# Layer 1 of four graph layers: adjacency first, as a turned float32 product, then the weight

### What is the reference?

```python
# layer 1: three graph convolutions
def gcn(x, adj, W, b):
    support = jnp.einsum('bnf,fh->bnh', x, W)
    return jnp.einsum('bnm,bmh->bnh', adj, support) + b
x = relu(gcn(x, adj, W1, b1)); x = relu(gcn(x, adj, W2, b2)); out = gcn(x, adj, W3, b3)

# layer 3
q, k = jnp.split(x @ W_qk.T, 2, axis=-1)          # 64 columns each
scores = jnp.einsum('bnd,bmd->bnm', q, k) / 8
w = softmax(jnp.sum(scores * adj, axis=-1, keepdims=True), axis=1)
out = w * (x @ W_v.T)
```

### Which lines change?

In layer 1 the product with the adjacency comes first: `turned(k)` multiplies the rows (stationary, a 128 x 128 chunk at a time) with the turned adjacency (moving, 128 columns), both in plain float32, four products. Its result lies in PSUM with features on the partitions, and is split into `featT`. `support(k)` then multiplies it with the weight (12 products of 512 columns, as before); the bias is added in PSUM by VectorE, and ScalarE writes the Relu to SBUF as plain float32 rows, which the next `turned` reads. `adjT` becomes one float32 tile with no high and low parts. In layer 3 queries and keys are copied together as float32, and one float32 product of 64 columns takes the place of the two `float32r` products. Layers 2 and 3 use other slots of `featT` (`late(p)` is `p + 2`) and other PSUM banks.

```diff
-        adjT = sb("adjT", [P, PAIRS, 2, P], F32R)
+        adjT = sb("adjT", [P, PAIRS, P])
...
+        more_x = sb("more_x", [P, 2, D])
+        hidden_x = [t[:, i] for t in (row_scratch, more_x) for i in range(2)]
...
-            def turn1(q):
-                pe.wait_ge(s_norm[0], q + 1)
...
-                turn(feat_ps[q % IN_FLIGHT], xs[:, q, :]).then_inc(s["turn1_mm"], 1)
+            def turned(k):
+
+                x = xs[:, slot_pair(k), :] if slot_step(k) == 0 else hidden_x[k % IN_FLIGHT]
+                if slot_step(k) == 0:
+                    pe.wait_ge(s_norm[0], slot_pair(k) + 1)
+                else:
+                    pe.wait_ge(s["relu"], hidden_count(k - IN_FLIGHT))
+                if k < 2:
+                    pe.wait_ge(s["adjT"], 1)
+                    for part in ("edge_i", "y2_hi", "y2_lo"):
+                        pe.wait_ge(s[part], PAIRS)
+                else:
+                    pe.wait_ge(s["z_lo"], k - 1)
+                for c in range(C):
+                    cols = slice(c * P, (c + 1) * P)
+                    last = mm(turned_ps[k % 2][:, cols], x[:, cols], adjT[:, slot_pair(k), :], start=True, stop=True)
+                last.then_inc(s["z_mm"], 1)
...
-            def aggregate(k):
-                pe.wait_ge(s["node_hi"], k + 1)
-                pe.wait_ge(s["node_lo"], k + 1)
-                q = slot_pair(k)
-                pe.wait_ge(s["adjT_lo"], 1)
-                mix(feat_ps[q % IN_FLIGHT], adjT[:, q], nodes[k % 3]).then_inc(s["gcn_mm"], 1)
-
-            def turn_hidden(k):
-
-                pe.wait_ge(s["hidden"], hidden_count(k))
-                turn(feat_ps[slot_pair(k) % IN_FLIGHT], row_scratch[:, k % 2, :]).then_inc(s["turn_hidden_mm"], 1)
...
-                mm(dst, adjT[:, p, H, :], k3[:, p % 2], start=True, stop=False)
-                mm(dst[:, 0, :], adjT[:, p, L, :], k3[:, p % 2, H], start=False, stop=True).then_inc(s["nbr3_mm"], 1)
+                mm(nbr3_ps(p), adjT[:, p, :], qk3[:, p % 2, 1], start=True, stop=True).then_inc(s["nbr3_mm"], 1)
...
             mix_hop1(PAIRS - 2)
+            turned(1)
             turn_trans(PAIRS - 1)
             support(0)
+            mix_hop1(PAIRS - 1)
             mix_hop0(PAIRS - 2)
-            mix_hop1(PAIRS - 1)
-            turn1(2)
+            turned(2)
             support(1)
             mix_hop0(PAIRS - 1)
-            turn1(3)
-            aggregate(0)
-            for k in range(2, SLOTS):
+            for k in range(2, SLOTS - 1):
+                turned(k + 1)
                 support(k)
-                if slot_step(k - 2) < GCN_STEPS - 1:
-                    turn_hidden(k - 2)
-                elif turned_after(k) is not None:
-                    turn1(turned_after(k))
-                if k == SLOTS - 2:
-                    turn2(0)
-                    turn2(1)
-                aggregate(k - 1)
                 for group in setup_after.get(k, ()):
                     setup(group)
+                if k in TURN2_SLOTS:
+                    turn2(TURN2_SLOTS.index(k))
             query(0, 0)
-            aggregate(SLOTS - 1)
+            support(SLOTS - 1)
...
+            def turned_high(k):
+                wait(act, s["support_mm"], k - 1)
+                high(feat(k % 2, H), chunks(turned_ps[k % 2]), s["z_mm"], k + 1, s["z_hi"])
...
+            def hidden_relu(k):
+
+                act.wait_ge(s["hidden"], hidden_count(k))
+                nc.scalar.activation(hidden_x[k % IN_FLIGHT], support_ps[k % 2], ACT.Relu).then_inc(s["relu"], 1)
...
+            def turned_low(k):
+                low(feat(k % 2, L), chunks(turned_ps[k % 2]), feat(k % 2, H), s["z_hi"], k + 1, s["z_lo"])
...
             def hidden(k):
 
-                dve.wait_ge(s["gcn_mm"], k + 1)
-                ve.tensor_tensor(row_scratch[:, k % 2, :], feat_ps[slot_pair(k) % IN_FLIGHT], bias_gcn[slot_step(k)][:],
-                                 ALU.add).then_inc(s["hidden"], 1)
-
-            def hidden_low(k):
-                q = slot_pair(k)
-                dve.wait_ge(s["feat_hi"], k + IN_FLIGHT + 1)
-                ve.scalar_tensor_tensor(out=feat(q, L), in0=chunks(feat_ps[q % IN_FLIGHT]), scalar=0.0,
-                                        in1=feat(q, H).bitcast(F32), op0=ALU.max, op1=ALU.subtract) \
-                    .then_inc(s["feat_lo"], 1)
+                dve.wait_ge(s["support_mm"], k + 1)
+                ve.tensor_tensor(support_ps[k % 2], support_ps[k % 2], bias_gcn[slot_step(k)][:], ALU.add) \
+                    .then_inc(s["hidden"], 1)
```

More of the change, by code:

```diff
@@ L113, in build @@
         blocksT = [sb(f"blocksT{i}", [P, 2, P], F32R) for i in range(2)]
-        prod3 = sb("prod3", [P, 2, 2, N])
-        q3 = sb("q3", [P, 2, E3])
-        k3 = sb("k3", [P, 2, 2, E3], F32R)
+        prod3 = sb("prod3", [P, 2, N])
+        qk3 = sb("qk3", [P, 2, 2, E3])
         cols = sb("cols", [P, 640])
@@ L162, in y2_sources @@
             return tuple((ps[:, 0:LEAD], slice(cols.start, cols.start + LEAD)) for ps, cols in second_y2_parts)
-        support_ps, feat_ps, setup_ps = [bank[1], bank[7]], [bank[6], bank[0], bank[2], bank[4]], [bank[3], bank[5]]
-        q2_ps, scores_ps, mix_ps, value_ps = [bank[1], bank[7]], bank[5:7], [bank[0], bank[4]], [bank[2], bank[4]]
-        x3T_ps, weight3_ps, value3_ps, rest3_ps = bank[3], bank[5:7], [bank[0], bank[4]], [bank[1], bank[7], bank[2]]
+        turned_ps, support_ps, setup_ps = bank[0:2], bank[6:8], [bank[3], bank[5]]
+        q2_ps, scores_ps, mix_ps, value_ps = [bank[2], bank[6]], [bank[5], bank[7]], [bank[0], bank[4]], [bank[1], bank[4]]
+        x3T_ps, weight3_ps, value3_ps, rest3_ps = bank[3], [bank[5], bank[7]], [bank[0], bank[4]], [bank[2], bank[6], bank[1]]
         FIRST3 = (D + 2 * E3) // 2
@@ L173, in x2T_ps, with late @@
             return bank[5] if p == 1 else bank[3]
+        def late(p):
+            return p + 2
         def scores_of(p):
@@ L183, in nbr3_ps @@
         def nbr3_ps(p):
-            return weight3_ps[p % 2][:, 0:P].rearrange("p (a n) -> p a n", a=2)
+            return weight3_ps[p % 2][:, 0:E3]
         def w3_bc_ps(p):
@@ L203, in build @@
             alpha0 den0 inv0 trans0 trans0T_mm trans0T_hi trans0T_lo hop1_mm y1_hi y1_lo hop_mm hop_bias
-            adjT_loaded adjT_hi adjT_lo
-            turn1_mm x1_bias feat_hi feat_lo support_mm node_hi node_lo gcn_mm hidden turn_hidden_mm
+            adjT_loaded adjT
+            x1_bias z_mm z_hi z_lo support_mm hidden relu
             x2T_mm x2T_hi x2T_lo x2_bias q2T_mm q2T_hi q2T_lo value_mm value_hi value_lo row_sum2 rowbias2 scores_mm
             scores2 exp2 attn2 inv2 probs2 probsT_mm probsT_hi probsT_lo mix_mm
-            x3T_mm x3T_hi x3T_lo rest3_mm q3 k3_hi k3_lo nbr3_mm w3 diag3 w3_bc_mm value3_mm
+            x3T_mm x3T_hi x3T_lo rest3_mm qk3 nbr3_mm w3 diag3 w3_bc_mm value3_mm
             neg3 exp3_all exp3 inv3 gate3 norm_rest
@@ L250, in build @@
         M_SLOT, V3_SLOT, V2_SLOT = 16, 18, 20
+        TURN2_SLOTS = (SLOTS - 5, SLOTS - 4)
         setup_after = {M_SLOT - 2: (ROW_WEIGHTS,), M_SLOT - 1: (CONST2,),
@@ L274, in hidden_count, with support_read @@
             return k // GROUP_SLOTS * (GROUP_SLOTS - IN_FLIGHT) + k % GROUP_SLOTS + 1
-        def turned_after(k):
-            return slot_pair(k + 2) if k + 2 < SLOTS and slot_step(k + 2) == 0 else None
+        def support_read(k):
+            if slot_step(k) == GCN_STEPS - 1:
+                return s_sum[1], slot_pair(k) + 1
+            return s["relu"], hidden_count(k)
         block = ctx.enter_context(nc.Block())
@@ L365, in _ @@
                 nc.gpsimd.memset(b[:], 0.0)
-            nc.gpsimd.memset(adjT[:].bitcast(F32), 0.0).then_inc(s["pool_const"], 1)
+            nc.gpsimd.memset(adjT[:], 0.0).then_inc(s["pool_const"], 1)
             def low_chunk(m, c):
@@ L391, in _, with residual_bias @@
             pool.wait_ge(s["bias_loaded"], 16 * 4)
-            def residual_bias(p, used, bias, done):
-                pool.wait_ge(used, p + 1)
+            def residual_bias(p, used, count, bias, done):
+                pool.wait_ge(used, count)
                 nc.gpsimd.tensor_tensor(xs[:, p, :], xs[:, p, :], bias[:], ALU.add).then_inc(done, 1)
@@ L405, in _ @@
                 if slot_step(k) == 0:
-                    residual_bias(slot_pair(k), s["turn1_mm"], bias_gcn3, s["x1_bias"])
+                    residual_bias(slot_pair(k), s["z_mm"], k + 1, bias_gcn3, s["x1_bias"])
                 if slot_step(k) == GCN_STEPS - 1:
@@ L409, in _ @@
             for p in range(PAIRS):
-                residual_bias(p, s["row_sum2"], bias_v2, s["x2_bias"])
+                residual_bias(p, s["row_sum2"], p + 1, bias_v2, s["x2_bias"])
                 if p >= 2:
@@ L552, in mix_hop0, with support @@
                 mix(hop0_ps[p % 2], blocksT[p % 2], nodes[2], start=False).then_inc(s["hop_mm"], 1)
-            def turn1(q):
-                pe.wait_ge(s_norm[0], q + 1)
-                if q < IN_FLIGHT:
```

(161 more changed lines are left out.)

49 lines of the change are left out of this document (7 added, 42 removed).

### Where does the old version spend its time?

One profiled execution on the slowest core, in us unless ns is written; L12 is line 12 of the kernel. 1 busy time (PEld: TensorE's weight loads), 2 busy tenths in 40 slices (PEclk: granted clock), 3 DMA queues, 4 the chain that ended last, 5 costly groups with the idle time before them and its releaser, 6 DMA issues.

```text
span 305.2 us, 4764 instructions; the slowest of 8 cores (304.6 to 305.3 us)
## 1 busy us (share of the span) xinstructions
PE 293.6 (96%) x1654; PEld 252.9 (83%) x1654; DVE 217.3 (71%) x611; ACT 133.3 (44%) x296; POOL 86.7 (28%) x94
## 2 busy tenths in 40 slices
PE   6999999999999999999999999999999999999990
PEld 4687888888877888888878888898989898999990
DVE  4756758866776675787893434688788878698775
ACT  3484235433453545336522235445333434346543
POOL 3153022202403039734740026514103031311111
PEclk9999999999999999999999999999999999999997
DMA  7997682304004000505404000000000000000113
GB/s 170 319 323 254 176 235 77 89 16 137 1 2 136 2 3 0 137 0 140 140 14 125 0 1 2 0 0 2 0 2 1 0 2 0 2 1 37 70 48 125
DMA packets 13140, 21.30 MB, mean 70 GB/s; under 512 B 2359, under 2 KB 3127, under 8 KB 13116
## 3 DMA queue, kind: packets, MB, share of 16 engines
q1 hardware_dynamic: 12960, 20.85, 23.5%
q10 hardware_dynamic: 156, 0.14, 0.1%
HBM read 18.89 MB, written 2.10 MB: 69 GB/s over the span
## 4 chain that ended last, share of the span: by engine, by line
PE 87%; DVE 5%; DMA 3%; SPq 1%; ACT 1%; issue 1%; DVEq 0%
PE bank L435 53%; PE bank L454 11%; PE bank L669 7%; PE bank L425 6%; PE bank L644 4%; DMA raw<-in_L_gnn_Wk_dram 3%; PE bank L446 3%; PE bank L692 1%; SPq L287 1%; DVE row_scratch L1360 1%; DVE blocks L1133 1%; DVE cols L1138 1%; DVE xs L1426 1%; PE bank L693 0%; ACT xs L848 0%
## 5 line engine op out<-in xcount | busy, mean ns | idle before, releaser
L834 ACT ACTIVATE nodes<-bank 128x512 fp32r<-128x512 f32 (+1 forms) x49 | 28.7, 587 | 68.6 <-PE bank L435 62.2
L1125 DVE TENSOR_TENSOR nodes<-bank,nodes 128x512 fp32r<-128x512 f32 x40 | 27.7, 691 | 33.9 <-ACT nodes L834 33.7
L435 PE MATMUL bank<-w_hop_q_v_qk,featT 128*128 128x320 f32 (+1 forms) x264 | 49.8, 338 | 0.0
L435 PE MATMUL bank<-w_gcn_v,featT 128*128 128x512 f32 x192 | 47.7, 397 | 0.0
L377 POOL TENSOR_TENSOR cols<-cols 128x1 f32<-128x1 f32 x32 | 18.0, 565 | 102.3 <-DVE cols L1145 102.3
L435 PEld LDWEIGHTS bank<-w_hop_q_v_qk,featT 128*128 128x128 f32 x264 | 41.9, 188 | 3.3
L435 PEld LDWEIGHTS bank<-w_gcn_v,featT 128*128 128x128 f32 x192 | 35.6, 188 | 8.1
L435 PE MATMUL bank<-w_hop_edge_gcn,featT 128*128 128x512 f32 (+2 forms) x240 | 42.1, 328 | 0.0
L435 PEld LDWEIGHTS bank<-w_hop_edge_gcn,featT 128*128 128x128 f32 x240 | 36.0, 189 | 4.7
L848 ACT ACTIVATE xs<-xs,cols 128x512 f32<-128x512 f32 (+1 forms) x32 | 25.3, 806 | 9.6 <-DVE cols L1150 9.6
L435 PE MATMUL bank<-w_gcn_m,featT 128*128 128x512 f32 x96 | 24.2, 401 | 0.0
(11 more groups left out here) (147 smaller groups left out, 508.7 us busy)
## 6 DMA issues: line engine op xcount, KB each, us to landing
raw<-in_L_gnn_Wk_dram SPq DMA_DIRECT2D x12, 256.0 KB, 9.1
raw<-in_L_gnn_W_dram SPq DMA_DIRECT2D x12, 256.0 KB, 7.6
xT_raw<-in_xT_dram SPq DMA_DIRECT2D x8, 256.0 KB, 4.9
xs<-in_x_dram SPq DMA_DIRECT2D x8, 256.0 KB, 7.9
out_dram<-xs SPq DMA_DIRECT2D x7, 256.0 KB, 2.0
raw<-in_L_gnn_Wv_dram SPq DMA_DIRECT2D x4, 256.0 KB, 9.1
raw<-in_L_gnn_Wq_w_dram SPq DMA_DIRECT2D x4, 256.0 KB, 3.8
raw<-in_L_gnn_Wk_w_dram SPq DMA_DIRECT2D x4, 256.0 KB, 3.8
```

Of the source, the lines that this page charges most:

```text
L435: last = mm(dst, featT[:, p % IN_FLIGHT, a, c, :], w[:, b, c, cols], start=c == 0 and i == 0, stop=stop and c == C - 1 and i == 2)
L834: return nc.scalar.activation(dst, src, ACT.Copy)
L1125: ve.tensor_tensor(dst, src, high.bitcast(F32), ALU.subtract).then_inc(done, 1)
```

### How long did it take before?

| what | value |
|---|---|
| median of 3 runs | 308.45 us (307.92 to 308.51) |
| the profiled execution's own time | 307.29 us |
| its span, slowest core | 305.2 us (cores: 304.6 to 305.3 us) |
| mean granted TensorE clock of the cores | 0.992 to 0.997 |
| TensorE products busy | 293.6 us, 96% of the span, 1654 records |
| VectorE busy | 217.3 us, 71% |
| ScalarE busy | 133.3 us, 44% |
| GpSimd busy | 86.7 us, 28% |
| chain that ended last | 87% on TensorE |

### What happened to the run time?

The edit saved 2.4% of the run time.

The changed kernel took 300.88 us (median of 4 runs) beside 308.19 us for the kernel before (4 runs): ratio 0.9761, 95% interval 0.9732 to 0.9789. One of the changed kernel's 4 executions was a slow one (321.36 us, with two cores at a granted clock of 0.885 and 0.887): the ratio leaves it out, the median of 300.88 us counts it, and without it the median is 300.59 us. Measured again on another occasion it took 301.28 us beside 308.04 us, ratio 0.9772 (0.9744 to 0.9799), 6.8 us less. The profiled execution took 301.16 us; its core spans are 298.2 to 299.4 us (before: 304.6 to 305.3 us) at granted clocks of 0.991 to 0.996.

What follows compares the result with a forecast made beforehand. TensorE was taken to bound the kernel; about 0.18 us saved per slot times 24 gave 4.3 us, layer 3 and the subtractions nothing, the handover plus or minus 1 us. Forecast 304.2 us, range 301.8 to 306.8 us.

Steps and rivals of the forecast that it cites:

- What bounds the kernel: Where the change acts: TensorE, busy nine tenths or more in nearly every slice, running layer 1's 24 slots back to back.
- The sum per slot: Layer 1, each of 24 slots: 1.13 us removed, 0.86 to 0.99 us added, saving about 0.18 us (0.14 to 0.27).
- The removed part: Layer 1 slot: four transposes at 0.44 us and the adjacency product at 0.69 us go, 1.13 us together.
- The added part: Layer 1 slot: four float32 products of 128 columns, eight records at 0.107 to 0.124 us, 0.86 to 0.99 us.
- the 64-column row: Profile before the change: a float32 product of 64 columns takes two records in 0.14 us, 0.07 us each.
- the 512-column row: Profile before the change: four float32 records with 512 columns take 1.72 us, 0.43 us each, or 0.84 ns a column.
- The stated range: Whole kernel: 301.8 to 306.8 us around the predicted 304.2 us.
- The handover: From layer 0 to layer 1: the order changes, put at plus or minus 1 us.
- Layer 3: Two records replace two, so TensorE gains nothing; VectorE and ScalarE each lose a small operation per pair off the path.
- VectorE's removed subtractions: The 16 VectorE subtractions of the hidden rows go and bring no time by themselves.
- The rival: Layer 1's 128-column products: unhidden stationary load, 0.17 us a record, 0.23 us more per slot, about 314 us; slower 0.09.

### Why the prediction fell short of the gain

- **What bounds the kernel.** It was forecast that TensorE bounds layer 1 and that every microsecond taken from a slot counts. That held. With the four float32 products of every slot issued twice the kernel took 322.46 us, 21.6 us more, where 24 x 0.89 us = 21.4 us of TensorE work had been added.
- **The sum per slot: the right mechanism, a mis-sized term.** The removed part (transposes 0.44 us, adjacency product 0.69 us, 1.13 us together) is gone as forecast. The added part was estimated at 0.107 to 0.124 us a record, and about 0.95 us a slot was put into the sum, with a saving of 0.18 us. It is 0.111 us a record and 0.89 us a slot, so 0.24 us are saved, 5.8 us in 24 slots instead of 4.3 us. This is the main cause of the outcome: the slot in the chain of waits went from 3.93 to 3.69 us. The estimate leaned on the 64-column row (0.07 us a record, 1.1 ns a column); by columns alone, 0.84 ns each from the 512-column row, it is 0.107 us. The Trainium skill, page "FP8 and Floating Point Precision", section "TensorE Precision Notes", has true FP32 as four passes through the array. The trace agrees: one product of 128 columns takes 0.222 us at a granted clock of 1.00, and four times 128 columns at 2.4 GHz are 0.213 us, an estimate from that page.
- **The stated range was narrower than its own terms.** The upper end of the saving (0.27 us a slot, 6.5 us) and 1 us at the handover give 301.0 us from the base of 308.45 us, near the measured 300.88 us; the range began at 301.8 us.
- **The handover, left at plus or minus 1 us, should have been sized.** In the kernel before TensorE stood idle for 0.67 us between layers 0 and 1, until VectorE's `blocks` were written, and its timeline shows it. The diff puts the second turned product right into that wait. Layer 1's first product with a weight came only 0.3 us later in its stretch, although 0.9 us more work had been put ahead of it: 0.6 us gained. With that product put behind the last transpose of layer 0, 0.36 us of the idle time came back and the stretch grew by 0.35 us. The remaining quarter of a microsecond wasn't isolated.
- **Layer 3 brings next to nothing.** Forecast as two records for two records with nothing gained, and so it was, but for 0.02 us a pair. Alone it gave a ratio of 1.0006 (0.9990 to 1.0022), with two added copies costing 0.65 us; the stretch that it touches went from 88.08 to 87.9 us.
- **VectorE's removed subtractions bring no time by themselves.** That held: with 16 subtractions of 0.68 us given back, one operand in PSUM as in the removed ones, the kernel took 301.20 us beside 301.28 us. With both operands in SBUF they took 1.17 us in the median, and the kernel took 305.58 us; that is more load than the change had removed.
- **The rival, an unhidden float32 load of the stationary operand (0.17 us a record, 314 us), did not come about.** No row of the kernel before gave that price. A record takes 0.111 us, near the 0.107 us of its columns alone.
- **The size of the gain beyond the chain.** The forecast of 304.2 us was 3.3 us too high: 1.5 us for the slots, 0.6 us for the handover, 0.16 us for layer 3, 0.3 us because the base was 308.45 us and the kernel before then measured 308.19 us, and 0.8 us of rest. The stretches account for the 6.3 to 6.4 us between the median spans; the times say 7.3 us in one measurement and 6.8 us in another. Of the 6.8 us, 0.2 us is a slowest core that lies closer to the others, and 0.2 us time outside the cores' spans. Something can hold one core of the kernel before: with only layer 3's part changed and layer 1 as before, one core of eight showed a VectorE instruction of 4.87 us, in place of 1.12 us, beside four of GpSimd's, and TensorE waited 1.34 us. That the changed kernel is spared this is not shown, and the last 0.5 us of the first measurement stay open.

### What carries over to other kernels?

When a product with a small matrix and transposes around it share the bound engine, count columns times passes. By the rows here a column costs 1.73 ns in plain float32 (0.222 us for 128), 3.8 times the 0.455 ns of a `float32r` product (12 of 512 columns in 2.80 us). Here the 64 x 64 adjacencies as a moving operand of 128 columns in plain float32 (four products of 0.222 us) replaced three reduced-precision products of 512 columns and four transposes, 1.13 us, and gave the turned layout for nothing. Before you put a plus or minus on a reordered handover, look at the one wait that ends there and at what the new order lays into it; and when you give work back to an engine as a test, give back the same kind of operands, and look at the duration of what you added before you believe the time.

### What did the runs show of the hardware?

- A plain float32 product of 128 columns with a new stationary chunk each time ran at 0.111 us a record, also when sixteen followed each other (1.78 us). The columns alone would be 0.107 us, an estimate from the 0.84 ns a column of the 512-column product, so the loads stayed hidden.
- VectorE's `tensor_tensor` of 128 x 512 with both operands in SBUF took 0.68 to 1.82 us in layer 1, median 1.17 us: nine began while a GpSimd `tensor_tensor` ran, took 1.08 to 1.82 us and ended 0.55 us behind its end; six began with none running, one in the last 0.1 us of one, and these took 0.68 us. With one operand in PSUM at the same places in the program all 16 took 0.67 to 0.68 us, nine of them begun beside a running GpSimd `tensor_tensor`. 16 of the first kind cost 4.3 us of the kernel's time (305.58 us against 301.28 us), 16 of the second kind nothing. The Trainium skill, page "SBUF — State Buffer", section "Who interferes with whom", has a VectorE instruction with two SBUF inputs contend with a GpSimd instruction that reads SBUF, and one with at most one SBUF input not. Both runs agree with it, by the numbers above.
- A `tensor_scalar` of 128 x 512 on VectorE took 4.87 us on one core, where it began 0.45 us into a run of four GpSimd instructions that lasted 5.03 us, and 1.11 to 1.12 us on the seven other cores of the same execution.
